# Context features paired per partition for the key and value weights of a gated cross-attention layer on eight Trainium2 cores

## The chip, the cores and the metric

The kernel runs on the 8 cores of one Trainium2 chip. Each core works alone on two of the sixteen sequences and holds its own copy of every weight; no core waits for another. The time of a run is the device time of the slowest core in microseconds.

## The reference

Per sequence of 256 tokens and 256 features, the layer is

```
x = x + tanh(g_xattn) * attention(layernorm(x), context, context)   # 16 heads of 16, causal
x = x + tanh(g_ffn)   * experts(layernorm(x))                      # top 2 of 8, LoRA experts on one shared FFN of 1024
```

In the attention `xq = layernorm(x) @ wq.T`, `xk = context @ wk.T` and `xv = context @ wv.T`. These three are sums over 256 features. A sum does not change when both of its factors take the features in another order, and that is all that the change makes use of.

## The kernel before

The program is written out by hand: each engine has its own list of instructions, and semaphores tie the lists together. TensorE follows the list STEPS (line 51). It starts with sixteen warm-up products on zeros (line 512), then keys of sequence 0 (`("k", 0)`), half of its values (`("v", 0, 0)`), the transpose of the normalised x of sequence 0 (`("xT", 0)`), its queries (`("q", 0)`), the other half of the values, and the scores.

A projection (`project`, line 317, whose products are line 320) adds up DK = 2 products of 128 features each. Feature block i lies in `cin[:, i, :]` for the context and in `wk[:, i, :]` or `wv[:, i, :]` for the weights; a partition holds one feature of each block. Before the change, partition p holds features p and 128 + p.

Inputs come by DMAs from two queues. SyncE (SP, the queue q1 of the profile) issues, in this order: `cin` of sequence 0 (line 282), `xin` of sequence 0 (283), `wq` (284), `xin` of sequence 1 (285), `wo`, `wi_in` twice, `w2_in`, and five small ones. ScalarE (ACT, the queue q10) issues `wk` (617), `wv` (618), `cin` of sequence 1 (619), `ab_in` (620) and `wb_in` (621). No DMA at the start waits for anything. Each of `cin` (one sequence), `xin` (one sequence), `wq`, `wk` and `wv` is 256 KB, moved in 256 runs of 1 KB. All of them have a semaphore of their own.

`("k", 0)` waits for `wk` and for `cin` of sequence 0 (lines 434 and 435), `("v", 0, 0)` for `wv` and the same `cin`. The layer norm of sequence 0 on VectorE (`layer_norm`, lines 695 to 709) waits for `xin` of sequence 0 (line 838); it takes its inverse root from GpSimd (`rstd`, line 931). `("xT", 0)` waits for the normalised rows, ScalarE evacuates it, and `("q", 0)` waits for that and for `wq`.

Of the kernel before, what the change touches and what calls it, by code (L numbers as in the profile page):

```python
# [14 lines left out]
P = 128  # L15
CORES = 8
ALL_BATCH, SEQ, D = 16, 256, 256
NB = ALL_BATCH // CORES
# [116 lines left out]
def flamingo_layer(nc, x, ctxT, g_xattn, g_ffn, wqT, wkT, wvT, woT, wiT, bi, w2T, bo, abT, bT, gate_b, out):  # L135
    with ExitStack() as ctx:
        def sb(name, shape, dt=F32):
            return ctx.enter_context(nc.sbuf_tensor(name, shape, dt))

        def sem(name):  # L140
            return ctx.enter_context(nc.semaphore(name))
# [8 lines left out]
        wq, wk, wv, wo = (sb(n, [P, DK, D]) for n in ("wq", "wk", "wv", "wo"))  # L150
# [58 lines left out]
        wq_loaded, wk_loaded, wv_loaded, wo_loaded = (sem(f"{n}_loaded") for n in ("wq", "wk", "wv", "wo"))  # L209
# [60 lines left out]

        x_rows = x.rearrange("(b t p) d -> b p t d", p=P, t=T)
        out_rows = out.rearrange("(b t p) d -> b p t d", p=P, t=T)
        c_cols = ctxT.rearrange("(n p) (b t) -> b p n t", p=P, b=NB)

        def by_rows(w):
            return w.rearrange("(n p) c -> p n c", p=P)

        block = ctx.enter_context(nc.Block())

        @block.sync  # L280
        def _(sp):
            sp.dma_start(cin[:, :, 0:SEQ], c_cols[0]).then_inc(c_loaded[0], 16)
            sp.dma_start(xin[:, 0:T, :], x_rows[0]).then_inc(x_loaded[0], 16)
            sp.dma_start(wq[:], by_rows(wqT)).then_inc(wq_loaded, 16)
            sp.dma_start(xin[:, T:2 * T, :], x_rows[1]).then_inc(x_loaded[1], 16)
            sp.dma_start(wo[:], by_rows(woT)).then_inc(wo_loaded, 16)
            for i in range(DK):
                sp.dma_start(wi_in[:, i:i + 1, :], by_rows(wiT[i * P:(i + 1) * P])).then_inc(wi_loaded[i], 16)
            sp.dma_start(w2_in[:], by_rows(w2T)).then_inc(w2_loaded, 16)
            sp.dma_start(gates[:, 0:1], g_xattn.rearrange("(a b) -> a b", a=1).partition_broadcast(P)).then_inc(small_loaded, 16)  # L290
            sp.dma_start(gates[:, 1:2], g_ffn.rearrange("(a b) -> a b", a=1).partition_broadcast(P)).then_inc(small_loaded, 16)
            sp.dma_start(bi_sb[:], bi).then_inc(small_loaded, 16)
            sp.dma_start(bo2[:], bo.rearrange("(a b) -> a b", a=1).partition_broadcast(P)).then_inc(small_loaded, 16)
            sp.dma_start(gb_sb[:], gate_b.rearrange("(a b) -> a b", a=1).partition_broadcast(P)).then_inc(small_loaded, 16)
            for n in range(NB * T):
                sp.wait_ge(out_ready, n + 1)
                b, t = divmod(n, T)
                sp.dma_start(out_rows[b][:, t, :], x1[:, n, :]).then_inc(out_stored, 16)
            sp.wait_ge(out_stored, 16 * NB * T)
# [218 lines left out]
        def _(act):  # L518
# [95 lines left out]
                    nc.scalar.activation(h_hi[:, slots_of(n).start + j, :], hidden[:, n % HSLOTS, j, :], ACT.Identity,  # L614
                                         bias=bi_sb[:, c:c + 1]).then_inc(h_hi_ready, 1)

            act.dma_start(wk[:], by_rows(wkT)).then_inc(wk_loaded, 16)
            act.dma_start(wv[:], by_rows(wvT)).then_inc(wv_loaded, 16)
            act.dma_start(cin[:, :, SEQ:2 * SEQ], c_cols[1]).then_inc(c_loaded[1], 16)
            act.dma_start(ab_in[:], by_rows(abT)).then_inc(ab_loaded, 16)  # L620
            act.dma_start(wb_in[:], by_rows(bT)).then_inc(wb_loaded, 16)
# [393 lines left out]
```

## Time and profile before

| | us |
|---|---|
| runs (3) | median 102.93, from 102.75 to 103.04 |
| the profiled execution | 103.4 |
| its span on the slowest core (core 3) | 101.7 |
| spans of the eight cores | 98.9 to 101.7 |
| granted TensorE clock | 1.000 on six cores, 0.996 on two |
| busy on core 3: PE, DVE, ACT, POOL | 95.1, 53.9, 43.7, 33.7 |

The span runs from the first to the last instruction of a core; 1.7 us of the profiled execution lie outside it. PE is TensorE's matrix products, PEld its weight loads, DVE is VectorE, ACT ScalarE, POOL GpSimd. The page also divides each DMA queue into packets; a packet is one contiguous run. All times below count from the start of the core's span.

### The profile page before, as it was taken

How to read it: one execution, taken by the hardware profiler on the slowest of the kernel's cores; microseconds unless marked ns; L12 is line 12 of the kernel's file. 1: busy time of each engine (PE TensorE's matmuls, PEld its weight loads, DVE VectorE, ACT ScalarE, POOL GpSimd, SP SyncE). 2: the span in 40 equal slices, each digit the busy share in tenths (PEclk: the TensorE clock that was granted, in tenths of full speed). 3: DMA queues.
4: the chain of work that ended last, by engine and by line, in shares of the span. 5: the costliest groups of instructions: out<-in, count | busy, mean ns of one | idle time of the engine just before them, and what ended most of it. 6: DMA issues, size and time to landing. Idle time of an engine off the chain costs nothing.

```text
span 101.7 us, 2353 instructions; the slowest of 8 cores (98.9 to 101.7 us)
## 1 busy us (share of the span) xinstructions
PE 95.1 (93%) x936; PEld 79.0 (78%) x936; DVE 53.9 (53%) x169; ACT 43.7 (43%) x89; POOL 33.7 (33%) x65
## 2 busy tenths in 40 slices
PE   5996769999999999999999999999999999999990
PEld 1336467677878767878767989899999999999980
DVE  4002650860716018688942554346795397798921
ACT  0220047459374871532399114413730628645400
POOL 6400220009996569999189600002000000000000
PEclk9999999999999999999999999999999999999999
DMA  0979999711000000000000000000000000000113
GB/s 9 182 201 313 298 325 338 237 24 47 0 0 6 0 0 10 3 0 0 6 0 3 6 0 0 0 0 0 0 6 0 0 0 6 0 0 0 57 46 106
DMA packets 5227, 5.67 MB, mean 56 GB/s; under 512 B 864, under 2 KB 4832, under 8 KB 5216
## 3 DMA queue, kind: packets, MB, share of 16 engines
q1 hardware_dynamic: 3984, 4.07, 13.4%
q10 hardware_dynamic: 1232, 1.45, 5.0%
q8 instruction: 7, 0.11, 0.4%
q14 instruction: 4, 0.03, 0.1%
HBM read 5.00 MB, written 0.52 MB: 54 GB/s over the span
## 4 chain that ended last, share of the span: by engine, by line
PE 84%; DMA 8%; DVE 3%; issue 1%; POOL 1%; ACT 1%; SPq 0%
PE psum L310 26%; PE psum L320 12%; PE psum L337 11%; PE psum L363 8%; DMA xin<-in_x 8%; PE psum L385 7%; PE psum L467 6%; PE psum L368 4%; PE psum L448 2%; PE psum L455 2%; PE psum L475 2%; PE psum L393 2%; PE psum L497 1%; PE psum L481 1%; DVE stats L700 1%
## 5 line engine op out<-in xcount | busy, mean ns | idle before, releaser
L895 POOL TENSOR_SCALAR_AFFINE_SELECT scratch<-scratch 128x256 f32<-128x256 f32 x32 | 11.9, 411 | 11.7 <-ACT scratch L554 11.7
L720 DVE TENSOR_REDUCE maxima<-psum 128x2 f32<-128x256 f32 x16 | 6.7, 421 | 16.2 <-PE psum L368 16.2
L554 ACT ACTIVATE scratch<-psum 128x768 f32<-128x768 f32 x16 | 12.1, 809 | 4.5 <-PE psum L393 4.4
L721 DVE TENSOR_REDUCE maxima<-psum 128x2 f32<-128x512 f32 x16 | 10.9, 683 | 0.0
L931 POOL TENSOR_TENSOR norm<-norm,minus_half 128x2 f32<-128x2 f32 x4 | 2.8, 694 | 23.8 <-DVE norm L705 23.8
L602 ACT ACTIVATE scratch<-psum,bi_sb 128x256 f32<-128x256 f32 x16 | 6.5, 473 | 7.5 <-PE psum L310 6.7
L310 PE MATMUL psum<-x2T_hi,wi_hi 128*128 128x256 f32 x32 | 9.4, 293 | 0.0
L310 PE MATMUL psum<-aT_hi,wb_hi 128*128 128x256 f32 x32 | 9.3, 291 | 0.0
L310 PE MATMUL psum<-x2T_hi,wi_lo 128*128 128x256 f32 x32 | 9.0, 282 | 0.0
L310 PE MATMUL psum<-aT_hi,wb_lo 128*128 128x256 f32 x32 | 9.0, 282 | 0.0
L310 PE MATMUL psum<-x2T_lo,wi_hi 128*128 128x256 f32 x32 | 9.0, 281 | 0.0
L337 PE MATMUL psum<-w_hi,h_hi 128*128 128x256 f32 x32 | 9.0, 281 | 0.0
L337 PE MATMUL psum<-w_lo,h_hi 128*128 128x256 f32 x32 | 9.0, 281 | 0.0
L310 PE MATMUL psum<-aT_lo,wb_hi 128*128 128x256 f32 x32 | 9.0, 281 | 0.0
L337 PE MATMUL psum<-w_hi,h_lo 128*128 128x256 f32 x32 | 9.0, 280 | 0.0
L363 PE MATMUL psum<-k,q 32*128 32x256 f32 (+1 forms) x128 | 8.9, 349 | 0.0
L363 PEld LDWEIGHTS psum<-k,q 32*128 32x128 f32 x128 | 6.8, 184 | 2.5 <-issue 1.6
L385 PE MATMUL psum<-q,k 32*128 32x128 f32 (+1 forms) x128 | 8.6, 349 | 0.0
L614 ACT ACTIVATE h_hi<-scratch,bi_sb 128x256 fp32r<-128x256 f32 x16 | 7.2, 503 | 3.2 <-PE psum L337 3.2
L385 PEld LDWEIGHTS psum<-q,k 32*128 32x128 f32 x128 | 6.5, 184 | 2.3 <-issue 1.8
L815 DVE SCALAR_TENSOR_TENSOR h_lo<-scratch,bi_sb,h_hi 128x256 fp32r<-128x256 f32 x16 | 7.0, 480 | 1.1 <-ACT h_hi L614 1.0
L512 PE MATMUL psum<-zeros 128*128 128x512 bf16 x16 | 6.2, 573 | 1.3 <-DVE zeros L826 1.3
(104 smaller groups left out, 212.1 us busy)
## 6 DMA issues: line engine op xcount, KB each, us to landing
wi_in<-in_wiT SPq DMA_DIRECT2D x2, 512.0 KB, 13.2
w_in<-in_w2T SPq DMA_DIRECT2D x1, 1024.0 KB, 15.1
xin<-in_x SPq DMA_DIRECT2D x2, 256.0 KB, 9.1
wb_in<-in_bT ACTq DMA_DIRECT2D x1, 512.0 KB, 12.3
out<-x SPq DMA_DIRECT2D x4, 128.0 KB, 1.7
wk<-in_wkT ACTq DMA_DIRECT2D x1, 256.0 KB, 7.6
cin<-in_ctxT SPq DMA_DIRECT2D x1, 256.0 KB, 7.2
wv<-in_wvT ACTq DMA_DIRECT2D x1, 256.0 KB, 8.5
```

What stands on the lines that cost most here:

```text
L310: last = mm(dst, lhs[a](i), rhs[b](i), start=first, stop=True, skip_group_check=True)
L320: last = mm(dst, lhs(i), rhs(i), start=first and i == 0, stop=True, skip_group_check=True)
L337: last = mm(result(b, t), a[:, slot, t * P:(t + 1) * P], w2[w][:, c, :], start=(c == 0 and k == 0 and t < banks), stop=True, skip_group_ch ...
L363: mm(dst, q[rows, m, t * P:(t + 1) * P], k[rows, m, 0:(t + 1) * P], start=(t == 1), stop=False, skip_group_check=True)
L385: mm(dst, k[rows, m, kt * P:(kt + 1) * P], q[rows, m, kt * P:SEQ], start=(kt == 0), stop=False, skip_group_check=True)
L554: nc.scalar.activation(probs[:, n % PROB_SLOTS, 2 * half:2 * half + 2, :], score_banks(fill)[:, :, 0:EDGE], ACT.Exp, scale=SCALE).then_inc ...
L602: last = nc.scalar.activation(relu1[:, n % HSLOTS, j, :], ps_of(fill)[:, j * SEQ:(j + 1) * SEQ], ACT.Relu, bias=bi_sb[:, c:c + 1])
L614: nc.scalar.activation(h_hi[:, slots_of(n).start + j, :], hidden[:, n % HSLOTS, j, :], ACT.Identity, bias=bi_sb[:, c:c + 1]).then_inc(h_hi ...
L720: v.tensor_reduce(maxima[n % 2][:, 0, at], ps[:, :, 0:P], AX.X, ALU.max, negate=True)
L721: v.tensor_reduce(maxima[n % 2][:, 1, at], ps[:, :, P:EDGE], AX.X, ALU.max, negate=True).then_inc(taken_sem(fill), 1)
L815: v.scalar_tensor_tensor(out=h_lo[:, slots_of(n).start + j, :], in0=hidden[:, n % HSLOTS, j, :], scalar=bi_sb[:, c:c + 1], in1=h_hi[:, slo ...
L895: p_.affine_select(out=blk, in_=blk, pattern=[[0, T], [1, P]], compare_op=ALU.is_ge, fill=0.0, base=0, channel_multiplier=-1).then_inc(mas ...
```

## The change

The three rearrangements that say which feature goes to which partition are changed from blocks (`(n p)`) to pairs (`(p n)`). Partition p now holds features 2p and 2p + 1 of the context, of `wk` and of `wv`. The two rows of a weight that belong to one partition are neighbours in memory, 2 KB in one piece, and the SBUF side was one piece of 2 KB already. The context of one sequence is half of a 2 KB row, so its two rows per partition are still two runs of 1 KB, now 2 KB apart instead of 256 KB. `wq`, which meets layernorm(x), keeps blocks. No compute instruction, semaphore or order of issue changes.

```diff
-        c_cols = ctxT.rearrange("(n p) (b t) -> b p n t", p=P, b=NB)
+        c_cols = ctxT.rearrange("(p n) (b t) -> b p n t", p=P, b=NB)

         def by_rows(w):
             return w.rearrange("(n p) c -> p n c", p=P)
+
+        def by_pairs(w):
+
+            return w.rearrange("(p n) c -> p n c", p=P)
@@
-            act.dma_start(wk[:], by_rows(wkT)).then_inc(wk_loaded, 16)
-            act.dma_start(wv[:], by_rows(wvT)).then_inc(wv_loaded, 16)
+            act.dma_start(wk[:], by_pairs(wkT)).then_inc(wk_loaded, 16)
+            act.dma_start(wv[:], by_pairs(wvT)).then_inc(wv_loaded, 16)
             act.dma_start(cin[:, :, SEQ:2 * SEQ], c_cols[1]).then_inc(c_loaded[1], 16)
```

## Rows read from the trace of the kernel before

**Rows 1.** The page: the span, and the chain that ended last, by engine and line.

```profile
span 101.7 us, 2353 instructions; the slowest of 8 cores (98.9 to 101.7 us)
PE 84%; DMA 8%; DVE 3%; issue 1%; POOL 1%; ACT 1%; SPq 0%
```

**Rows 2.** That chain in order of time, core 3: start us, us, what.

```profile
1.30 8.16 DMA xin<-in_x
...
9.48 0.77 DVE stats L700 x2
...
12.02 0.78 PE psum L448 x4
...
13.55 2.83 PE psum L320 x12
```

**Rows 3.** Timeline of core 3: start us, us, engine, line, tiles, idle before and releaser.

```profile
1.80 0.46 SPq L284 DMA_DIRECT2D wq<-in_wqT  x1
...
8.48 1.97 PE L320 MATMUL psum<-cin,wk 128*128 128x256 f32 x8 [1.05 <-DMA wk<-in_wkT]
...
10.29 1.03 PE L320 MATMUL psum<-wv,cin 128*128 128x256 f32 x4
...
12.02 0.76 PE L448 MATMUL psum<-ident,xn 128*128 128x128 f32 x4 [0.70 <-DVE xn L708]
```

**Rows 4.** Spans and granted clock of two of the eight cores.

```profile
core 1: 98.9 us, clock 1.000
...
core 3: 101.7 us, clock 1.000
```

**Rows 5.** Timeline of core 1, the layer norm's start and the transpose.

```profile
6.63 0.75 DVE L700 BATCH_NORM_STATS2 stats<-xin 128x6 f32<-128x256 f32 x2 [3.93 <-DMA xin<-in_x]
...
9.17 0.76 PE L448 MATMUL psum<-ident,xn 128*128 128x128 f32 x4 [0.22 <-DVE xn L708]
```

**Rows 6.** DMA issues of core 3: KB each, us from issue to landing.

```profile
wk<-in_wkT ACTq DMA_DIRECT2D x1, 256.0 KB, 7.6
cin<-in_ctxT SPq DMA_DIRECT2D x1, 256.0 KB, 7.2
wv<-in_wvT ACTq DMA_DIRECT2D x1, 256.0 KB, 8.5
wq<-in_wqT SPq DMA_DIRECT2D x1, 256.0 KB, 9.2
```

**Rows 7.** DMA queues, core 1, 9 to 10 us: packets, MB, share of 16 engines.

```profile
q1 hardware_dynamic: 136, 0.13, 56.7%
q10 hardware_dynamic: 136, 0.08, 28.9%
```

**Rows 8.** DMA queues, core 1, 10 to 11 us.

```profile
q10 hardware_dynamic: 118, 0.20, 63.1%
q1 hardware_dynamic: 110, 0.11, 39.5%
```

**Rows 9.** DMA queues, core 1, 17 to 18 us.

```profile
q1 hardware_dynamic: 353, 0.36, 106.8%
```

**Rows 10.** DMA queues, core 0, 15 to 16 us.

```profile
DMA packets 126, 0.41 MB, mean 406 GB/s; under 512 B 15, under 2 KB 31, under 8 KB 126
q1 hardware_dynamic: 123, 0.41, 104.1%
```

**Rows 11.** DMA queues, core 3, 2 to 9.5 us.

```profile
DMA packets 1664, 1.60 MB, mean 214 GB/s; under 512 B 85, under 2 KB 1662, under 8 KB 1664
q1 hardware_dynamic: 880, 0.85, 47.3%
q10 hardware_dynamic: 784, 0.75, 39.4%
```

## The prediction

> **What bounds the kernel now.** I began with the chain that ended last [rows 1]: 84% of the span is TensorE and 8% is one DMA. That DMA is the load of x of sequence 0, and the chain in order of time [rows 2] shows it at the front: issued at 1.30 us, landed 8.16 us later at 9.46. VectorE's statistics start at 9.48, the transpose on TensorE at 12.02, and the queries at 13.55. From there on TensorE carries most of the chain. So two stages matter: a load stage that ends at 12.02, and a TensorE stage behind it that this change doesn't touch.
>
> The timeline [rows 3] shows what TensorE does in the load stage. The keys start at 8.48, released by wk, and the first half of the values ends at 10.29 + 1.03 = 11.32. Then TensorE stands idle for 0.70 us until the transpose, released by the layer norm. Keys and values have 0.70 us of slack; x has none.
>
> That the rest is fixed can be read from two cores. Core 1 has its x statistics at 6.63, its transpose at 9.17 [rows 5] and a span of 98.9; core 3 has 9.48, 12.02 and 101.7 [rows 2, 4]. Statistics to transpose takes 2.54 us on both, and behind the transpose remain 98.9 - 9.17 = 89.7 and 101.7 - 12.02 = 89.7 us. What decides the time is therefore when x of sequence 0 lands on the core where it lands last, one for one.
>
> **The change part by part.** *Compute.* The products, their shapes and their SBUF addresses are the same. Only which feature lies where differs, on both factors alike. Cost 0, with nothing needed to hide it.
>
> *The weights' packets.* wk and wv go from 256 packets of 1 KB to 128 of 2 KB each. The trace before has no packet of 2 KB, so I take its price from the two sizes beside it. In the stretch where one queue moves 1 KB packets [rows 9], 353 packets used 106.8% of 16 engine microseconds: 17.09 us, 48.4 ns each. In the stretch dominated by 4 KB packets [rows 10], 0.41 MB used 104.1%, 16.66 us, which is 40.6 ns per 1000 bytes or 166 ns per 4 KB. A straight line through both is 9.1 ns per packet and 39.3 ns per KB, so 2 KB cost 87.7 ns. Two 1 KB packets cost 96.8. The saving is 9.1 ns per pair. One engine has 8 of wk's new packets and 8 of wv's, so 16 x 9.1 = 0.15 us of engine time. The bounds of a 2 KB packet are 83 (half of 166) and 96.8 ns.
>
> The Trainium skill ("DMA: Bandwidth & Descriptors", "Why small descriptors are slow (HBM only)") gives a packet about 3 cycles on top of one for each 32 bytes. That would be 3 of 35 cycles for 1 KB, an estimate of 4 ns on the measured 48.4, where the two rows give 9.1; by the page's price the pairs would save 0.07 us.
>
> *Who gets the engines.* This is the larger term. Both queues share the same 16 engines, and the queue windows show how. From 9 to 10 us on core 1, both sent 136 packets, though q1's weighed 0.13 MB together and q10's 0.08 [rows 7]. One microsecond later q10 had reached wb's 4 KB packets: 118 packets against 110, but 0.20 MB against 0.11 [rows 8]. The queues take equal numbers of turns, whatever the turns carry. Before the change both carry 1 KB at the start, 880 against 784 packets on core 3 from 2 to 9.5 us [rows 11]. After it, each turn that q10 takes for wk or wv lasts 87.7 instead of 48.4 ns.
>
> x's last packet on an engine is the 32nd of q1 (16 of cin, 16 of x). At 784 to 880, q10 has had 32 x 784/880 = 28.5 turns by then. All 16 new turns of wk and wv fall in them, followed by turns of cin of sequence 1 that used to come later. x's last packet is behind the same number of turns, and 16 of these are longer by 39.3 ns: 16 x 39.3 = 0.63 us later. Nothing hides this, since x is what the chain waits for. Below, it could come to nothing or to a gain, if turns go by bytes after all (rivals). Above, the 256 KB that now go ahead of x are moved at the pace that core 3 really had in this stretch, 214 GB/s [rows 11], which takes 1.22 us. I take 0.63, because the price of a longer turn is read from packets and the rest of the slow pace is waiting whose cause the page doesn't show.
>
> The Trainium skill says (same page, "Queues, rings and completion order") that an engine goes round its queues a packet at a time; that is the rule against this change, and the equal counts agree. It also says ("SWDGE vs HWDGE vs iDMA") that packets of GpSimd's own path should hold at most 4096 bytes, of several descriptors. If the two queues here took turns of 4 KB, q1 would have sent about four packets for each 4 KB one; the row has 110 to 118. By that rule the result is the second rival's.
>
> *The rest of the loads.* cin of sequence 0 has 16 packets ahead on its queue and at most 16 longer turns between them, so it lands at most 0.63 later than 0.81 + 7.2 = 8.0. The keys then start at 8.63 at worst instead of 8.48 and the values end at 11.5, in front of a transpose at 12.65: hidden. wk and wv land earlier; nothing gains from that. wq is needed by the queries at 13.55 and landed at 1.80 + 9.2 = 11.0 [rows 3, 6]. It may be 0.63 late too, still in front. The two issues on ScalarE and its later issues may be shorter or stay as they are; ScalarE's first work is after the transpose, so this is 0 either way. cin's own two rows move nearer together in memory at the same packet size. The nearest row is the 1 KB stretch with rows far apart [rows 9], which ran at full pace, so I give it 0.
>
> *Sum.* On the profiled execution: 103.4 (span 101.7 and 1.7 around it) + 0.63 = 104.0. It lay 0.47 above the median of the runs, which I take as the base: 102.93 + 0.63 = 103.56.
>
> **The rivals.** *1. Nothing to measure.* Either the DMAs are still cut in 1 KB, or the core that is slowest has its slowest DMA engine late for reasons that the turns don't add to. For the latter speaks that 104 turns per engine passed on core 3 in 7.5 us [rows 11], 72 ns a turn. The 60th turn (32 + 28.5) at this mean pace is at 2 + 4.4 = 6.4, yet x was complete at 9.46. One engine is 3.1 us behind the mean, and its waiting might swallow 0.63. Against it: longer turns are also its turns. Time 102.9.
>
> *2. Faster: fewer packets ahead of x.* The mechanism is the waiting between packets, in the load stage on the slowest core. If queues share by bytes when both have much to send, and each packet costs the observed 72 ns of elapsed time instead of 48.4, then x has some 44 packets in front instead of 60. That is 16 x 72 = 1.15 us less, and the 16 double ones give back 0.63: x lands 0.52 earlier and the time is 102.4. It would be limited by the 0.70 us of slack of the values. It decides from the point where q10 takes about 9 turns fewer than before ahead of x (0.63 / 0.072 = 8.7 balance the longer ones). For it speaks that x came 2.85 us earlier on core 1 with the same packets [rows 2, 5], so much of the waiting can vanish. Against it stand the equal counts.
>
> *3. Slower still.* The slow pace is one of bytes: 1.22 us as bounded above, 104.15.
>
> **How the numbers follow.** The forecast of 103.56 with its own range 103.25 to 104.15 has 0.45, rival 3 (to 104.6) has 0.09, rival 1 has 0.22, rival 2 has 0.24. About 0.3% (0.31 us) is what a measurement can tell from no change. So slower 0.54, same 0.22, faster 0.24. The two tails hold 0.2 when the range goes from 102.35 (half of rival 2 is inside) to 104.3.
>
> **What would show it.** In the trace after: fewer packets on q10 by 256, else the runs were not joined. Equal packet counts of both queues from 2 to 9 us, with more MB on q10. wk landing clearly earlier after its issue than 7.6 us, x of sequence 0 later, on most of the eight cores. The transpose still 2.54 us behind the statistics and 89.7 us behind it unchanged. The forecast is wrong if q10 takes about half as many turns as q1 while wk and wv load, if x lands no later, or if TensorE's idle time ahead of the transpose is gone and the keys or values end last.

## The result, and the profile after

| | before | after |
|---|---|---|
| runs, median us | 102.99 (102.75 to 103.32, 4 runs) | 105.45 (104.92 to 105.63, 4 runs) |
| ratio after / before | | 1.0198, 95% interval 1.0118 to 1.0278 |
| profiled execution, us | 103.4 | 105.44 |
| span of the slowest core, us | 101.7 (core 3) | 103.7 (core 7) |

The change makes the kernel about 2% slower. The sign was forecast, the size was not: 0.6 us of the 2.5. A fifth execution after, 104.22 us, is in the ratio and not in the median. Ratios, here and below, leave out executions in which a whole die ran at a lower clock and those over 1.5% above their kernel's fastest, which can be executions in which one core alone lost clock; medians don't.

The page after, of its slowest core: span, granted clock in 40 slices, DMA queue q10, chain.

```profile
span 103.7 us, 2353 instructions; the slowest of 8 cores (99.5 to 103.7 us)
...
PEclk9999999556999999999999999999999999999999
...
q10 hardware_dynamic: 976, 1.45, 5.4%
...
PE 81%; DMA 11%; DVE 2%; SPq 2%; issue 1%; POOL 1%
```

The 256 packets are gone (1232 before, 976 now, the same 1.45 MB), so the runs were joined. The chain is again TensorE and one load of x, as in [rows 1], but now it is the x of sequence 1 (below). What is new is PEclk: 5, 5 and 6 tenths in three slices, where it was 9 throughout on core 3 before. The cores after, with their mean granted clock:

```profile
core 0: 100.3 us, clock 0.998
core 1: 103.1 us, clock 0.983
core 2: 102.7 us, clock 0.983
core 3: 99.5 us, clock 1.000
core 4: 100.5 us, clock 0.996
core 5: 102.7 us, clock 0.983
core 6: 100.5 us, clock 1.000
core 7: 103.7 us, clock 0.966
```

The cores fall into two kinds. Four kept the clock, or nearly, and took 99.5 to 100.5 us, which is inside the 98.9 to 101.7 of before. Four lost some of it and took 102.7 to 103.7. Both dies have both kinds. It is so in every execution on record: 19 of the 40 cores of the five executions have a mean clock of 0.966 to 0.983, and the slowest core is each time one of them.

Core 5 after, timeline (start us, us, engine, line, tiles, idle before):

```profile
6.89 1.89 PE L324 MATMUL psum<-cin,wk 128*128 128x256 f32 x8
8.62 1.03 PE L324 MATMUL psum<-wv,cin 128*128 128x256 f32 x4
8.97 0.75 DVE L704 BATCH_NORM_STATS2 stats<-xin 128x6 f32<-128x256 f32 x2 [6.27 <-DMA xin<-in_x]
...
11.50 0.76 PE L452 MATMUL psum<-ident,xn 128*128 128x128 f32 x4 [1.85 <-DVE xn L712]
...
13.04 3.39 PE L324 MATMUL psum<-xT,wq 128*128 128x256 f32 x8 [0.78 <-ACT xT L524]
```

Keys and values end at 9.65. TensorE then idles 1.85 us for the normalised x, does 0.76 us of transposes and idles another 0.78. The queries, eight products of the shape that the keys have in [rows 3], where they took 1.97 us, take 3.39. The windows of that stretch (us, busy of PE, PEld, DVE, ACT, POOL, then PEclk, DMA share, GB/s) name the reason:

```profile
11.00:12.00 1.00, 0.50 (x4) 0.38 (x4) 0.73 (x2) 0.00 (x0) 0.00 (x0) 1.00 1.03 285
12.00:13.00 1.00, 0.26 (x2) 0.02 (x1) 0.63 (x2) 0.71 (x2) 0.00 (x0) 0.76 0.97 309
13.00:14.00 1.00, 0.96 (x2) 0.84 (x3) 0.54 (x4) 0.47 (x1) 0.31 (x1) 0.50 1.07 346
14.00:15.00 1.00, 1.00 (x4) 0.80 (x3) 0.58 (x2) 0.00 (x0) 0.38 (x1) 0.50 0.93 282
15.00:16.00 1.00, 1.00 (x4) 0.82 (x3) 0.15 (x1) 0.00 (x0) 0.00 (x0) 0.53 0.98 387
16.00:17.00 1.00, 1.00 (x6) 0.78 (x5) 0.00 (x0) 0.54 (x1) 0.00 (x0) 1.00 1.06 373
```

The granted clock fell to 0.50, 1.2 instead of 2.4 GHz, while TensorE stood idle in front of the queries, and came back some 3.4 us later (an estimate from the 0.76 and 0.53 of the windows at its two ends). From transpose to end this core took 102.7 - 11.50 = 91.2 us, against 89.7 before: 1.5 us, of which the queries are 1.4. Cores 1 and 2 did the same (queries 3.65 and 3.53 us).

The Trainium skill ("TensorE: Matmul & The Clock Gate", "What's actually happening") calls the low clock the default, which activity releases; the rows above agree as far as a fall behind idle time goes.

Whether the two idle pieces around the transposes act as one or each for itself, no run here parts.

Core 7, the slowest, lost it elsewhere. Its chain, in order of time:

```profile
2.62 11.59 DMA xin<-in_x
...
14.23 0.77 DVE stats L704 x2
...
16.84 0.67 PE psum L452 x4
17.50 2.05 PE psum L367 x14
```

This is x of sequence 1, landed at 14.21. Its transpose waited for it, TensorE idled 1.25 us, and the scores behind it took 2.05 us for fourteen products that took 1.46 before (core 3). The low clock lasted from a little past 18 to nearly 25 us here: the window 18 to 19 has 0.57, 24 to 25 has 0.52, those between 0.50. Transpose of sequence 0 to end: 103.7 - 9.82 = 93.9, 4.2 us more than before. Of these 1.25 are the wait for x, and some 2.9 are left for the clock.

### The profile page after: what moved, and what is told of

Same layout as the page of the kernel before. It is cut to its first block, busy times and chain, and to the rows that moved or that the text cites. A ratio compares the mean times of both kernels' runs of the same rounds, so it can differ in the third digit from the quotient of the medians.

```text
span 103.7 us, 2353 instructions; the slowest of 8 cores (99.5 to 103.7 us)
## 1 busy us (share of the span) xinstructions
PE 96.7 (93%) x936; PEld 81.0 (78%) x936; DVE 53.8 (52%) x169; ACT 44.0 (42%) x89; POOL 33.7 (32%) x65
## 3 DMA queue, kind: packets, MB, share of 16 engines
q10 hardware_dynamic: 976, 1.45, 5.4%
## 4 chain that ended last, share of the span: by engine, by line
PE 81%; DMA 11%; DVE 2%; SPq 2%; issue 1%; POOL 1%
PE psum L314 25%; DMA xin<-in_x 11%; PE psum L341 11%; PE psum L324 9%; PE psum L367 8%; PE psum L389 8%; PE psum L471 6%; PE psum L372 4%; PE psum L459 3%; PE psum L397 2%; PE psum L452 2%; PE psum L479 2%; PE psum L501 1%; PE psum L485 1%; DVE stats L704 1%
## 5 line engine op out<-in xcount | busy, mean ns | idle before, releaser
L367 PE MATMUL psum<-k,q 32*128 32x256 f32 (+1 forms) x128 | 9.5, 365 | 0.0
L389 PE MATMUL psum<-q,k 32*128 32x256 f32 (+1 forms) x128 | 8.9, 374 | 0.0
L389 PEld LDWEIGHTS psum<-q,k 32*128 32x128 f32 x128 | 7.2, 201 | 2.0 <-issue 1.9
L524 ACT ACTIVATE max_row<-psum 128x256 fp32r<-128x256 f32 x8 | 3.1, 386 | 9.7 <-PE psum L459 9.7
```

The costliest lines, as they stand in the source:

```text
L367: mm(dst, q[rows, m, t * P:(t + 1) * P], k[rows, m, 0:(t + 1) * P], start=(t == 1), stop=False, skip_group_check=True)
L389: mm(dst, k[rows, m, kt * P:(kt + 1) * P], q[rows, m, kt * P:SEQ], start=(kt == 0), stop=False, skip_group_check=True)
```

## The experiments

Theory A: the larger packets of the ACT queue bring wk, wv early and x later, TensorE idles longer in one piece between values and transpose, and the clock falls. Rivals: the new place of the context's rows (B), a clock that falls for another reason (C), x simply late (D). The ratios are each against runs of the kernel before on the same chip. The last column counts the executions in which at least one core had a mean clock of 0.950 to 0.984, out of those in which no core was below 0.950. The kernel before, in the four groups of runs that it was compared in, has 17 of 75, so it isn't free of the loss either, but with never more than two cores and never below 0.978.

| run | what | ratio | 95% interval | clock lost |
|---|---|---|---|---|
| e1 | pairs, 1 KB packets | 1.0007 | 0.996 to 1.0055 | 3 of 9 |
| e2 | blocks, 2 KB packets | 1.0214 | 1.0142 to 1.0286 | 4 of 4 |
| e3 | change + 5 products ahead of the transpose | 1.0017 | 0.9982 to 1.0052 | 1 of 9 |
| e4 | before + the same 5 | 0.9985 | 0.9945 to 1.0024 | 0 of 10 |
| e5 | change + 5 more warm-up products | 1.0044 | 1.001 to 1.0078 | 1 of 10 |
| e6 | change, x issued ahead of the context | 1.0029 | 0.9981 to 1.0076 | 5 of 10 |
| e7, e12 | before, x issued ahead of the context | 0.9899, 0.9985 | 0.9794 to 1.0003, 0.9946 to 1.0024 | 1 of 4, 1 of 11 |
| e11 | the same + 5 more warm-up products | 0.9994 | 0.9952 to 1.0035 | 0 of 11 |
| e8 | before, wq issued ahead of x | 1.0442 | 1.0354 to 1.053 | 4 of 4 |
| e16 | e8 + 14 products ahead of the transpose | 1.031 | 1.0206 to 1.0414 | 0 of 3 |
| e9 | only wv in 2 KB | 1.0252 | 1.019 to 1.0314 | 5 of 6 |
| e15 | e9 + 5 products ahead of the transpose | 1.0048 | 1.0 to 1.0096 | 1 of 10 |
| e10 | only wk in 2 KB | 1.0293 | 1.0237 to 1.0349 | 5 of 5 |
| the change | | 1.0198 | 1.0118 to 1.0278 | 5 of 5 |

### Packet size or place of the rows: e1 and e2

Both diffs are cut: wv is treated like wk. The host stores each row of e1's weights twice over, so that a row is 2 KB long and only its first half is read.

```diff
-            act.dma_start(wk[:], by_pairs(wkT)).then_inc(wk_loaded, 16)
+            act.dma_start(wk[:], by_pairs(wkT)[:, :, 0:D]).then_inc(wk_loaded, 16)
...
+    def wide(w):
+        return lay(np.concatenate([w, w], axis=1))
```

> The change with its feature pairs, but wk and wv are read from tensors with a row pitch of 2 KB, so their packets are 1 KB again (q10 back to 1232 packets). Theory A, the packet size is the cause (heavier turns of q10, earlier weights, a longer idle stretch of TensorE ahead of the transpose, a lower clock behind it): everything returns to before, 103.0 us, from 102.6 to 103.5, keys start near 7.2 us on the mean of the cores, wk lands 4 to 7.6 us after its issue, no stretch of the queries at the low clock. Rival B, the place of the context's rows (pairs 2 KB apart instead of 256 KB) is the cause: the time stays near 105.4 us.

```diff
+    def paired(w):
+        return lay(w.reshape(DK, P, D).transpose(1, 0, 2).reshape(D, D))
...
-            act.dma_start(wk[:], by_rows(wkT)).then_inc(wk_loaded, 16)
+            act.dma_start(wk[:], by_pairs(wkT)).then_inc(wk_loaded, 16)
```

> The kernel before with its feature blocks and its reading of the context, but the host stores the two rows of a partition of wk and wv side by side, so their packets are 2 KB (q10 has 976). Theory A (packet size): as slow as the change, 105.4 us, from 104.6 to 105.8, wk landing 2.8 to 3.5 us after its issue, three or more cores with a mean granted clock near 0.98. Rival B (place of the context's rows): as before, 103.0 us.

e2 has before's blocks and the whole loss of the change, in all four executions: the packets of 2 KB are enough, and rival B isn't needed. e1 has the change's pairs and, by its ratio, the speed of before. But three of its nine executions, which are not in that ratio, took 106.0 to 106.4 us with one core at a clock of 0.963 to 0.967, lower than in any of the 75 of the kernel before, and its median of 103.77 lies above the 102.6 to 103.5 that I had expected. Whether the context's pairs or the longer rows of e1 bring these three is open; no trace shows one. Core 4 of e2 repeats the picture of core 5 above, with a low clock that lasts longer:

```profile
11.19 0.77 PE L451 MATMUL psum<-ident,xn 128*128 128x128 f32 x4 [1.89 <-DVE xn L711]
12.74 3.75 PE L323 MATMUL psum<-xT,wq 128*128 128x256 f32 x8 [0.78 <-ACT xT L523]
16.29 1.91 PE L323 MATMUL psum<-wv,cin 128*128 128x256 f32 x4
```

The values behind the queries take 1.91 us, where core 5 above needs 1.03. From transpose to end this core took 104.0 - 11.19 = 92.8 us, 3.1 more than before.

### Filling the idle time: e3, e4, e5

```diff
             for s in STEPS:
+                if s == ("xT", 0):
+                    for _ in range(FILL):
+                        mm(bank[5], zeros[:, 0:P], zeros[:], start=True, stop=True)
                 step(s)
```

> The change plus five products on zeros (128x512, the warm-up's kind) between the first half of the values and the transpose of x. They take 5 x 0.21 = 1.1 us of TensorE where it stood idle 0.2 to 1.85 us. Theory A with the clock as its larger part (behind the long idle stretch the queries took 3.2 to 3.7 us instead of 1.97): the cores with 1.3 us or more of idle keep the clock, and the time falls to about 103.2 to 104.0 us; what is left is x's later landing and the late x of sequence 1 on some core. Rival C, the clock falls for a reason that has nothing to do with the idle stretch ahead of the transpose: 105.4 us or, with the added work, up to 106.

> The kernel before with the same five products. Its TensorE was idle 0 to 0.72 us there and its clock was full, so there is nothing to win: theory A expects 103.0 to 103.4 us, the slowest core's 1.1 us of added work being 0.7 us idle before and 0.4 us new. If the kernel before also loses clock in its unprofiled executions, it would come out faster than 103.0.

Five products that compute nothing needed take the change from 1.0198 back to 1.0017, and the executions that lose clock from 5 of 5 to 1 of 9. They do nothing measurable for the time of the kernel before (0.9985), so it isn't that they help any kernel. In e3, core 6 has x later than any core of before (statistics at 9.54) and keeps its clock:

```profile
9.66 1.24 PE L522 MATMUL psum<-zeros 128*128 128x512 bf16 x5
12.07 0.76 PE L453 MATMUL psum<-ident,xn 128*128 128x128 f32 x4 [1.17 <-DVE xn L716]
13.61 1.96 PE L325 MATMUL psum<-xT,wq 128*128 128x256 f32 x8 [0.78 <-ACT xT L528]
```

```diff
-WARM_UP = 16
+WARM_UP = 21
```

> The change with 21 warm-up products instead of 16, so TensorE's idle time is filled ahead of the keys instead of behind the values. Theory A says in its sharper form that the keys' early start opens the idle stretch: with the warm-up ending some 1.1 us later, the keys start near 8 us, the stretch ahead of the transpose shrinks to 0.7 us or less, the queries take 1.97 us on every core, and the time is 103.2 to 104.0 us. Rival C (the low clock comes from x's lateness or from anything after the values): 105.4 us.

The same amount of work ahead of the keys does nearly as well: 1.0044. In its profile the queries took 1.97 us on all eight cores, even on core 6, which idled 1.35 us ahead of the transpose, more than the 0.7 that I had expected at most. Rival C is out, as neither x nor anything behind the values was touched.

### The clock with 1 KB packets: e8 and e16

```diff
-            sp.dma_start(xin[:, 0:T, :], x_rows[0]).then_inc(x_loaded[0], 16)
             sp.dma_start(wq[:], by_rows(wqT)).then_inc(wq_loaded, 16)
+            sp.dma_start(xin[:, 0:T, :], x_rows[0]).then_inc(x_loaded[0], 16)
```

> The kernel before, 1 KB packets, with wq issued ahead of x of sequence 0. x is 16 packets of q1 and as many of q10 later: 32 x 48.4 to 72 ns = 1.5 to 2.3 us, while the keys stay where they are, so the idle stretch ahead of the transpose grows from 0.7 to 2.2 us or more. Theory A: the clock falls here too although all packets are 1 KB, the queries take 3.2 to 3.7 us on most cores, and the time is 1.5 to 2.3 us for x plus 1.5 to 2.2 for the clock: 106 to 107.3 us. Rival (the low clock is tied to 2 KB packets): only x's delay, 104.5 to 105.3 us, clock full.

> The kernel before with wq ahead of x (108.4 us before this edit), plus fourteen products on zeros (3.0 us) in the idle stretch of 2.3 to 4.0 us ahead of the transpose. Theory A parts its loss of 5 us in two: what x's later landing costs stays (about 2.5 to 3 us), the clock's part goes (queries back to 1.97 us, 1.5 to 2.2 us). Expected 106.0 to 106.8 us. If the clock had no part in it, 108.4 or more.

e8's median is 108.44 us, more than expected. All eight cores lost clock (means 0.950 to 0.984). Its slowest, core 4, in the timeline and in windows (columns as above):

```profile
14.64 1.11 PE L448 MATMUL psum<-ident,xn 128*128 128x128 f32 x4 [4.02 <-DVE xn L708]
...
16.54 3.75 PE L320 MATMUL psum<-xT,wq 128*128 128x256 f32 x8 [0.78 <-ACT xT L520]
20.08 1.69 PE L320 MATMUL psum<-wv,cin 128*128 128x256 f32 x4
```

```profile
11.00:12.00 1.00, 0.00 (x0) 0.00 (x0) 0.00 (x0) 0.00 (x0) 0.00 (x0) 0.58 0.85 183
12.00:13.00 1.00, 0.00 (x0) 0.00 (x0) 0.85 (x3) 0.00 (x0) 0.00 (x0) 0.50 0.98 303
```

TensorE had stood still since 10.62. With the stretch filled, e16 takes 106.81 us and the queries 1.97 again; here its slowest core, 5, whose x came at 12.53:

```profile
12.39 3.19 PE L518 MATMUL psum<-zeros 128*128 128x512 bf16 x14
...
15.41 0.60 PE L449 MATMUL psum<-ident,xn 128*128 128x128 f32 x4
16.79 1.97 PE L321 MATMUL psum<-xT,wq 128*128 128x256 f32 x8 [0.78 <-ACT xT L524]
```

So e8's loss of 5.1 us (108.44 against 103.31) parts into 3.3 that e16 keeps (106.81 against 103.55 in its group), which is the late x and what the filling itself delays, and 1.9 for the clock (5.13 less 3.26). The two profiles show the same behind the transpose, where x has no part: 91.2 to 92.8 us on the cores of e8, 89.5 to 90.0 on those of e16. Packet size isn't needed for the clock to fall.

### One weight alone: e9, e10, e13, e14, e15

> Pairs for all features, but only wv in 2 KB packets; wk keeps 1 KB through a row pitch of 2 KB. The keys wait for wk and so start about as before, x gets 8 longer turns in front (8 x 39.3 ns = 0.31 us). If the early keys open the idle stretch, the time stays near before: 103.0 to 103.9 us, few cores at a low clock. If any heavier turn ahead of x does it, about half of the change's loss: 104.2 to 104.8 us.

> The mirror: only wk in 2 KB packets. x gets the same 8 longer turns, and the keys can start earlier. If the early keys open the idle stretch: 104.3 to 105.6 us, with cores at a low clock. If only the sum of the heavier turns counts: the same time as with wv alone.

Each is the change with the other weight kept at 1 KB as in e1. wk alone behaves as expected in kind, and worse in size: seven of eight cores lost clock, and the ratio is 1.0293. Its core 2:

```profile
12.20 0.76 PE L452 MATMUL psum<-ident,xn 128*128 128x128 f32 x4 [1.97 <-DVE xn L712]
13.74 3.75 PE L324 MATMUL psum<-xT,wq 128*128 128x256 f32 x8 [0.78 <-ACT xT L524]
```

wv alone I had expected to be nearly harmless. It isn't, with 1.0252 (medians 105.68 against 103.56). Its one profile is of its fastest execution (103.87 us against 104.9 to 106.5), where every core kept the clock. Hence a second look, and the filling:

> The changed kernel itself on the chip of this group, as the yardstick for the versions with one weight in 2 KB packets, which were compared in another group. Expected from its first comparison: ratio 1.012 to 1.028. If it comes out at 1.025 or more, the versions with one weight alone lose no more than the change does, and the dose is not half and half.

> Only wv in 2 KB packets once more. Its first profile was of its fastest execution (103.87 us, clock full on all cores) while the others took 104.9 to 106.5. Theory A: in an execution of 105 us or more, the slowest core shows a mean clock of 0.98 or less and queries of 3.0 us or more. Rival D: the loss has nothing to do with the clock; then such an execution shows x of sequence 0 landing 1.5 us or more later than before, with the clock at 1.00.

> Only wv in 2 KB packets, plus the five products on zeros ahead of the transpose. Theory A: back to 103.2 to 104.0 us like the change with the same filling. Rival D (x is simply late): no gain, 105 to 106 us.

e13 and e14 gave no ratio, too few executions of that group being comparable, and e13's question, the dose, stays open. e14's is answered by the cores' mean clocks, which are on record for every execution. In its executions of 106.65 and 105.49 us the slowest core had 0.965; in those of 103.68 and 102.94 no core was below 0.996. e9 is the same: in its five of 104.89 us and more the slowest core had 0.965 to 0.983, and in the one of 103.87 none was below 0.997. e15 agrees: with the five products the wv version is at 1.0048. So the loss of this version is the clock's too, and rival D is out for it. Where in the kernel the clock fell is seen in no trace, as both profiles are of executions that kept it.

### x ahead of the context: e6, e7, e11, e12

```diff
-            sp.dma_start(cin[:, :, 0:SEQ], c_cols[0]).then_inc(c_loaded[0], 16)
             sp.dma_start(xin[:, 0:T, :], x_rows[0]).then_inc(x_loaded[0], 16)
+            sp.dma_start(cin[:, :, 0:SEQ], c_cols[0]).then_inc(c_loaded[0], 16)
```

> The change with x of sequence 0 issued ahead of its context on SP's queue. x then has 16 packets of q1 fewer in front and lands about 1 us earlier, the context about 1 us later, so the keys start later and the values end when the transpose is ready. Theory A: no low clock, time 102.0 to 103.0 us. Rival: the keys, now waiting for the context, end so late that the transpose waits for them: 103 to 104 us.

> The kernel before with the same swap. Theory A: x lands about 1 us earlier, but the values then end last: keys start near 8.5 to 9 us on the slowest core, values end near 11.5 to 12, so 102.5 to 103.3 us, hardly different from before. If it is as fast as the change with the swap, the 2 KB packets bring nothing in either order.

> The kernel before with x of sequence 0 issued ahead of its context and 21 warm-up products instead of 16, which fill TensorE's idle time ahead of the keys (1.3 to 2.1 us on the slower cores of the version without them). Theory A: the slowest core ends as in that version or 0.3 us earlier, and no execution loses clock: 102.3 to 103.0 us, 0.3 to 0.9% faster than before. Rival: the longer warm-up holds the keys back on every core and the time is that of before.

> The version with x first and the short warm-up once more, on the same chip as the one with the long warm-up, since its first comparison left 0.979 to 1.000 open. Theory A: 102.5 to 103.2 us, ratio 0.99 to 1.00, with now and then an execution above 104 where a core loses clock in the idle time ahead of the keys.

Issuing x first doesn't rescue the change. Its ratio of 1.0029 is that of the five executions in which no core lost clock; in the five others one or two did, and the median of all ten is 104.35 us against 103.31, where I had expected no low clock and 102.0 to 103.0. The profile is of one of the five. Its core 0 (103.5 us) kept the clock through the queries and lost it behind the wait for the x of sequence 1, whose statistics started at 15.59:

```profile
18.20 0.67 PE L452 MATMUL psum<-ident,xn 128*128 128x128 f32 x4 [1.27 <-DVE xn L712]
```

```profile
20.00:21.00 1.00, 1.00 (x10) 0.58 (x7) 0.24 (x1) 0.00 (x0) 0.00 (x0) 0.50 0.33 85
```

It is the place where core 7 of the change lost it. For the kernel before, x first does nothing that can be measured: 0.9899 at first, 0.9985 in the second comparison, whose interval is the narrower, and 0.9994 with the longer warm-up. x did land far earlier, by 2.4 to 3.9 us when the cores of e7's profile are set against those of before's, but the keys then waited for the context. Core 6 of e7:

```profile
5.65 0.75 DVE L700 BATCH_NORM_STATS2 stats<-xin 128x6 f32<-128x256 f32 x2 [2.95 <-DMA xin<-in_x]
9.15 1.97 PE L320 MATMUL psum<-cin,wk 128*128 128x256 f32 x8 [1.42 <-DMA cin<-in_ctxT]
```

The bound moved from one load to another. e11 lost no clock in its eleven executions, as expected, but at 103.31 us it missed the 102.3 to 103.0 that I had expected. No version beat the kernel before clearly.

## Why the prediction was right in sign and wrong in size

**Compute costs nothing.** Right: the products are the same, and e1, with pairs, is at 1.0007.

**The queues take equal turns.** Right. Core 5 before and after, from 2 to 5 us, by queue (packets, MB, share of 16 engines). Before:

```profile
q1 hardware_dynamic: 277, 0.27, 40.4%
q10 hardware_dynamic: 199, 0.20, 32.2%
```

After:

```profile
q10 hardware_dynamic: 197, 0.37, 44.0%
q1 hardware_dynamic: 240, 0.24, 32.7%
```

q10 kept its 200 turns and carried 0.37 instead of 0.20 MB, and q1 lost 37 packets. Rival 2, shares by bytes, is out.

**x lands 0.63 us later.** Nearly right on the mean, and not on the core that counted. Over all eight cores x's statistics start at 7.78 us on the mean in the three profiles of kernels with 1 KB packets and x in its old place (before, e1, e4: 7.83, 7.56, 7.96), and at 8.31 in four with 2 KB (after, e2, e3, e5: 8.03, 8.31, 8.47, 8.42). That is 0.53 us. The latest of the eight starts at 9.13 and 9.22 on the mean of the same profiles, only 0.09 apart. In e3, where the clock is kept, this term and the filling are all that is left, and the ratio of 1.0017 says they are 0.2 us with an interval from -0.2 to 0.5. So the forecast's only priced term was too large for the slowest core; rival 1's remark that its waiting might swallow the longer turns was closer.

**Keys, values and wv landing early: "hidden", "nothing gains from that".** This is the step that failed. I asked of the context's lateness whether it would push the values past the transpose, and of the weights' earliness only whether something would gain. Nothing gained, but something lost. wk landed 2.8 to 3.5 us after its issue on the eight cores, where it took 3.9 to 7.6 before. The values ended at 9.49 on the mean of the cores instead of 10.05, the transpose began at 10.56 instead of 10.44, and the idle stretch between them grew to 1.29 us and more on four of the cores, where it had been 0.72 at most.

**"A TensorE stage behind it that this change doesn't touch", 89.7 us.** This held on three of the four cores that kept the clock (core 3 after: 99.5 - 9.82 = 89.7, core 6: 100.5 - 10.57 = 89.9, core 0: 90.0) and failed on those that lost it (91.2 to 93.9). Core 4 kept it and took 90.7, as it waited 0.61 us for the x of sequence 1. The constant was read from cores that had a clock of 1.00 and x of sequence 1 in time, and it holds only with both. The missing term of the sum is the clock: 1.5 to 1.9 us on cores 1, 2 and 5 (91.5, 91.6 and 91.2 against 89.7, clock 0.983), and about 3 where the low clock lasts nearly 7 us instead of 3.4, as on core 7 and on core 4 of e2 (0.966 and 0.967). With 1.5 and 0.1 in place of 0.63, the sum would have been 102.93 + 1.6 = 104.5; the measured 105.45 lies above it because in three of the five executions the slowest core was at 0.966 or 0.967.

**The x of sequence 1** was not in the sum at all. It is queued behind the same heavy turns, and its statistics start at 13.32 us on the mean in the 2 KB profiles, 12.36 in the 1 KB ones. Where it comes at 14 or later its transpose may have to wait: 1.25 us on core 7 (14.23), none on core 2 (14.66), which was late itself.

**wq "still in front".** It was on all eight cores of the change's profile. In e2, with the same packets, core 2 waited for it:

```profile
12.79 1.99 PE L323 MATMUL psum<-xT,wq 128*128 128x256 f32 x8 [1.52 <-DMA wq<-in_wqT]
```

That core kept its clock and wasn't the slowest (102.3 us).

**What stays open.** How long an idle stretch must be is not a matter of length alone: in the change's own profile core 0 idled 1.35 us and kept the clock while core 2 lost it after 1.29, in e10 core 7 kept it after 1.95, and in e2 core 3 lost it after 0.83 (queries 3.41 us). No run fills the wait ahead of the transpose of sequence 1, where core 7 of the change and core 0 of e6 lost the clock; that the filling ahead of sequence 0 leaves only 1 of 9 and 1 of 10 executions with a loss is not explained by it. Open is too why, with wv alone, 7 of the 8 cores that lost clock in e9 and e14 were at 0.965 to 0.967, and what brings the three such executions of e1.

## What to carry to other kernels

Ask of a transfer that gets faster not only who gains but what the engines do between its work and the next: an earlier start of work that isn't the bound makes one longer idle stretch out of two short ones, and on TensorE that can halve the clock, here for 3.4 to nearly 7 us and in e8 longer. On a kernel on eight cores the time is that of the unluckiest core, so a loss that hits each core only now and then is paid in nearly every run: with wv alone 8 of 80 cores lost clock, in 7 of 10 executions. If such a stretch is unavoidable, try a few products on zeros in it (here five, 1.1 us): they kept the clock in eight of nine executions of the change and cost nothing that could be measured. Look at the clock of every core in every execution. And larger packets on one queue take engine time from the other, so ask which queue the critical transfer is on.

## What was not expected of the hardware

The two queues' turns stayed equal with packets of twice the size (197 against 199 in the same 3 us), yet the latest of eight cores hardly moved: the spread between cores (statistics of x at 6.63 to 9.48 us with identical programs) is several times the effect of the packets, 0.53 us on the mean. And a core whose TensorE was idle for 1.85 us, with transposes and 0.78 us of further idling behind, ran at 0.50 of its clock from 13 us or earlier to nearly 16, though it was fully busy again from 13.04 on.
